# Four edits to a graph attention and expert kernel: one-hots on ScalarE, three row buffers, heads in the order K Q V, third tile prepared by VectorE

## What was changed

- **project_nodes**: three row buffers in place of two; the products lie in memory of `G[1]`; the part of `flag_windows` behind the reduction over partitions becomes `place_windows` and goes to the end of VectorE's program.
- **sum_edges**: ScalarE makes the one-hots, as relu(1 - |target - number|), one Abs per tile and one Relu for 7 or 6 tiles, a unit ahead; VectorE keeps the transposed one-hots.
- **project_heads**: the matrices go in the order K, Q, V; lengths and scaling of a tile follow in its own step; heads of the tile before are transposed ahead of V. VectorE divides the third tile's rows and takes their statistics ahead of the loop; GpSimd did the dividing.
- **attend**: the first head is staged in two pieces of columns; K_lo comes behind the first maxima.

```diff
-        row = [sb(f"row{b}", [P, ROW]) for b in range(2)]
+        row = [sb(f"row{b}", [P, ROW]) for b in range(ROWS)]
...
+        def place_windows(dve, step):
+            dve.wait_ge(extremes_reduced, 1)
             step(nc.vector.tensor_scalar(bad[:, 0:1], outside_all[:, 0:1], float(P - 1), None, ALU.is_gt))
...
                 step(nc.vector.tensor_scalar(wide_range[:, :], bound_all[0:1, H:H + 1], RANGE, None, ALU.is_gt))
+                place_windows(dve, step)
...
                 def early(p, u):
...
-                    dve.wait_ge(summed, through(p, u, ONEHOTS))
+                    dve.wait_ge(scored, through(p, u, ONEHOTS))
                     nc.vector.tensor_scalar(onehot_T[o][:, 0:nt * ne], targets_row[b][:, 0:nt * ne], numbers_of(window[b][:, :]),
                                             None, ALU.is_equal).then_inc(onehots_ready, 1)
-                    for t0 in range(0, nt, ONEHOT_TILES):
-                        t1 = min(t0 + ONEHOT_TILES, nt)
-                        nc.vector.tensor_tensor(
-                            onehot[o][0:ne, t0:t1, :],
...
+                def onehots(p, u, k):
+                    o, (_, ne), g, (t0, t1) = u % ONEHOTS, sizes(u), ORDER[u], onehot_tiles(u)[k]
+                    if k == 0:
+                        act.wait_ge(summed, through(p, u, ONEHOTS))
+                    if u == 0 and k == 0:
+                        act.wait_ge(relative_moved, p + 1)
+                    for t in range(t0, t1):
+                        last = nc.scalar.activation(onehot[o][0:ne, t, :], iota_row[0:ne, :], ACT.Abs,
+                                                    bias=relative[0:ne, g * TG + t:g * TG + t + 1], scale=-1.0)
+                    last.then_inc(onehot_steps, 1)
+                    act.wait_ge(onehot_steps, onehot_step(p, u, k) + 1)
+                    nc.scalar.activation(onehot[o][0:ne, t0:t1, :], onehot[o][0:ne, t0:t1, :], ACT.Relu,
+                                         bias=1.0, scale=-1.0).then_inc(onehot_steps, 1)
+
                 def one_pass(p):
+                    for k in range(len(onehot_tiles(0))):
+                        onehots(p, 0, k)
                     for u in range(GROUPS):
                         for k in range(len(parts(u))):
                             exponentials(p, u, k)
+                            if u + 1 < GROUPS and k < len(onehot_tiles(u + 1)):
+                                onehots(p, u + 1, k)
...
+        MATRICES = (1, 2, 0)
...
                 def results(t, b):
-                    act.wait_ge(projected, 3 * t + 1)
+                    for m in range(2):
+                        act.wait_ge(projected, 3 * t + m + 1)
+                        nc.scalar.activation(square[b][m][:, :], psP[b][m + 1][:, :], ACT.Square).then_inc(squared, 1)
+
+                def values(t, b):
+                    act.wait_ge(projected, 3 * t + 3)
                     nc.scalar.activation(V[:, bass.ds(t, 1), :].rearrange("p o d -> p (o d)"), psP[b][0][:, :], ACT.Copy).then_inc(v_read, 1)
...
-                        if not (first and b == 0):
-                            lengths(t - 1, 1 - b)
                         results(t, b)
+                        lengths(t, b)
+                        values(t, b)
...
                 def pair(j, first, last):
                     for b in range(2):
                         t = 2 * j + b
+                        if first and b == 0:
+                            root_of(t + 2, b)
+                        elif not last:
+                            prepare(t + 2, b)
                         if not last:
-                            prepare(t + 2, b)
                             norm(t + 2, b)
                         if not (first and b == 0):
-                            scale(t - 1, 1 - b)
+                            store(t - 1, 1 - b)
+                        scale(t, b)
                         if not last:
                             low_part(t + 2, b)
-                        if not (first and b == 0):
-                            store(t - 1, 1 - b)
...
                 dve.wait_ge(sums_loaded[1], 16)
                 invert_sums(*S_PARTS[1])
+                rows_of(2, 0)
+                low_part(1, 1)
...
+                    for k, m in enumerate(MATRICES):
                         if first and b == 0:
-                            pe.wait_ge(w_lo_ready, m + 1)
-                        if first and b == 0 and m == 2:
+                            pe.wait_ge(w_lo_ready, k + 1)
+                        if k == 2 and first and b == 0:
                             transpose(1, 1)
-                        if not first and m == 2:
+                        elif k == 2:
+                            transpose_heads(t - 1, 1 - b)
+                        if m == 2 and not first:
                             pe.wait_ge(stored, 2 * t - 2)
...
-                nc.scalar.activation(Q[0][rows, :], QT[rows, 0, :], ACT.Copy).then_inc(first_staged, 1)
-                nc.scalar.activation(K_hi[0][rows, :], KT[rows, 0, :], ACT.Copy).then_inc(first_staged, 1)
-                nc.scalar.activation(K_hi[0][others, :], KT[rows, 0, :], ACT.Copy).then_inc(first_staged, 1)
+                for q0, q1 in FIRST_COLUMNS:
+                    nc.scalar.activation(Q[0][rows, q0:q1], QT[rows, 0, q0:q1], ACT.Copy).then_inc(first_staged, 1)
+                    nc.scalar.activation(K_hi[0][rows, q0:q1], KT[rows, 0, q0:q1], ACT.Copy).then_inc(first_staged, 1)
+                    nc.scalar.activation(K_hi[0][others, q0:q1], KT[rows, 0, q0:q1], ACT.Copy).then_inc(first_staged, 1)
```

## The computation

```python
def gnn(x, src, dst, Ws, Wb, a_w, a_b):            # on layernorm(x)
    for h in range(8):
        Wx = x @ Ws[h] + Wb[h]
        s = Wx[dst] @ a_w[h, :64] + Wx[src] @ a_w[h, 64:] + a_b[h]
        alpha = segment_softmax(leaky_relu(s, 0.2), dst)
        outs.append(segment_sum(alpha[:, None] * Wx[src], dst, n))
x = x + gnn(layernorm(x))
def ffn(x):                                        # on layernorm(x)
    hx = layernorm(x) * ln_g + ln_b
    q, k, v = heads(hx @ Wq), heads(hx @ Wk), heads(hx @ Wv)
    q, k = l2norm(q) * 8 * qn_g, l2norm(k) * 8 * kn_g
    y = merge(softmax(causal(q @ k.T / 8)) @ v) @ Wo
    gate = softmax(y @ gate_W + gate_b)
    return sum(gate[:, e] * (gelu(y @ W1[e] + b1[e]) @ W2[e] + b2[e]) for e in range(8))
x = x + ffn(layernorm(x))
```

## Baseline

| stretch, us | stage | PE | VectorE | ScalarE | GpSimd | PE clock |
|---|---|---|---|---|---|---|
| 0 to 71 | project_nodes | 46.5 | 49.6 | 22.7 | 3.5 | 0.92 |
| 71 to 88 | gathers ahead, stage change | 0 | 0.2 | 0 | 7.9 | 0.50 |
| 88 to 298 | sum_edges | 171.4 | 159.1 | 7.6 | 150.3 | 0.87 |
| 298 to 327 | project_heads, first tiles | 11.9 | 17.6 | 12.6 | 3.3 | 0.69 |
| 327 to 432 | project_heads, the rest | 93.0 | 63.1 | 36.9 | 11.6 | 0.94 |
| 432 to 620 | attend | 177.7 | 114.9 | 91.4 | 90.9 | 0.95 |
| 620 to 923 | end of attend, combine_heads, run_experts | 287.1 | 104.6 | 92.7 | 89.7 | 0.98 |

### One profiled run, no edit

How to read it: one execution, slowest core, us unless ns; L and a number is a source line. 1 busy time by engine, 2 the same in 40 slices (tenths; PEclk the granted TensorE clock), 3 DMA queues, 4 the chain that set the end, 5 groups by cost and what they waited for, 6 DMA issues and landing times. The chain is left out here.

```text
span 923.2 us, 12062 instructions
## 1 busy us (share of the span) xinstructions
PE 787.6 (85%) x4089; PEld 631.5 (68%) x4089; DVE 509.0 (55%) x949; ACT 263.7 (29%) x521; POOL 357.2 (39%) x364
## 2 busy tenths in 40 slices
PE   4860799798796588995899999997899999999998
PEld 3640577677685366784577777775787888888886
DVE  5780787787785646666745556655425333222233
ACT  3320000000000433343344444443433122333221
POOL 1004777777772012102554554420204134442242
PEclk9985788889899779997799999999899999999999
DMA  8415899888985200001000000001203011101003
GB/s 187 176 62 140 249 290 284 289 289 257 308 241 170 92 1 1 0 1 45 1 1 16 16 16 6 10 16 30 93 0 94 1 47 47 40 6 45 0 1 111
DMA packets 53057, 84.83 MB, mean 92 GB/s; under 512 B 22875, under 2 KB 26971, under 8 KB 53008
## 3 DMA queue, kind: packets, MB, share of 16 engines
q0 software_dynamic: 12512, 41.61, 14.9%
q1 hardware_dynamic: 35102, 38.56, 12.9%
q10 hardware_dynamic: 5394, 4.03, 1.5%
HBM read 72.32 MB, written 11.87 MB: 91 GB/s over the span
## 5 line engine op out<-in xcount | busy, mean ns | idle before, releaser
L1927 DVE SCALAR_TENSOR_TENSOR X<-psum,gates,X 128x512 f32<-128x512 f32 x80 | 60.1, 751 | 145.5 <-PE psum L1959 145.5
L154 POOL DMA_INDIRECT G<-source_table,sources x109 | 110.8, 1016 | 41.4 <-issue 39.5
L941 PE MATMUL psum<-G,onehot 128*128 128x260 f32 x468 | 116.3, 412 | 9.7 <-DVE G L867 9.7
L941 PEld LDWEIGHTS psum<-G,onehot 128*128 128x128 f32 x468 | 95.2, 206 | 28.2 <-DVE G L867 12.1
L1846 POOL TENSOR_TENSOR hid_lo<-hid,hid_hi 128x1024 fp32r<-128x1024 f32 (+1 forms) x24 | 48.4, 2029 | 134.9 <-ACT hid_hi L1879 134.9
L1562 PE MATMUL psum<-Qs,K_hi 128*128 128x256 f32 (+3 forms) x176 | 88.8, 508 | 3.0 <-ACT PT L1427 2.7
L1463 DVE TENSOR_REDUCE part_max<-psum 128x1 f32<-128x512 f32 (+1 forms) x112 | 60.8, 579 | 38.2 <-PE psum L1543 33.0
L1578 PE MATMUL psum<-w_stage,Vs 128*128 128x512 f32 (+1 forms) x192 | 73.8, 481 | 0.1
L1876 ACT ACTIVATE hid<-psum,b_col 128x512 f32<-128x512 f32 (+1 forms) x48 | 29.5, 614 | 147.5 <-PE psum L1946 134.2
L867 DVE TENSOR_TENSOR G<-G 128x512 f32<-128x512 f32 x109 | 68.1, 690 | 0.9 <-ACT G L909 0.9
L1427 ACT ACTIVATE w_stage<-psum 128x512 f32<-128x512 f32 (+1 forms) x96 | 43.7, 471 | 57.2 <-PE psum L1563 56.9
(11 more groups left out here) (265 smaller groups left out, 1713.2 us busy)
## 6 DMA issues: line engine op xcount, KB each, us to landing
w_stage<-in_L_ffn_W_dram SPq DMA_DIRECT2D x16, 512.0 KB, 4.7
targets_row<-target_table SPq DMA_DIRECT2D x12, 416.0 KB, 7.7
held<-sums SPq DMA_DIRECT2D x13, 260.0 KB
sums<-flush SPq DMA_DIRECT2D x13, 260.0 KB, 4.1
source_table<-row SPq DMA_DIRECT2D x10, 260.0 KB, 2.1
sums<-zeros ACTq DMA_DIRECT2D x1, 2600.0 KB, 9.7
QT<-inverse_row SPq DMA_DIRECT2D x7, 320.0 KB, 3.6
out_dram<-X SPq DMA_DIRECT2D x4, 512.0 KB
```

The costliest lines, as they stand in the source:

```text
L154: nc.gpsimd.indirect_dma_start(G[0:ne, t, :], None, source_table, bass.IndirectOffsetOnAxis(ap=sources[0:ne, n:n + 1], axis=0)).then_inc(g ...
L941: last = nc.tensor.matmul(psN[b][i], onehot[o][0:ne, t, :], G[b][0:ne, t, i * HALF:(i + 1) * HALF], start=(t == 0), stop=(t == nt - 1))
L1927: nc.vector.scalar_tensor_tensor(X[:, t, :], psE[t % NO][:, :], gates[:, t, bass.ds(e, 1)], X[:, t, :], ALU.mult, ALU.add).then_inc(mixed, 1)
```

## On the chip

The edit saved 3.1% of the run time.

| | median, us | range, us | runs |
|---|---|---|---|
| before | 927.25 | 925.98 to 928.05 | 6 |
| changed | 897.99 | 896.88 to 901.77 | 6 |

The ratio is 0.9691 (95% interval 0.9671 to 0.9711): 28.7 us of 927.25 by the ratio, 29.3 us between the medians. The two profiled executions, 924.97 and 898.57 us, are 26.4 us apart; the execution profiled before was itself 2.3 us under its median and the one profiled after 0.6 us over its own, so that 2.9 us of the gain are in no row.

The account below looks back on a forecast made before the run. Each stage has its own limit: VectorE for nodes, GpSimd's gathers for edges, PE for heads. 5.5 + 2 + 17 + 0.3, about 25 us of 927.75, less 1 us for new waits; predicted 903.5 us, 8 in 10 between 897 and 912.

Parts of the forecast that it names:

- Node stage: Node stage: a third row buffer removes about 2.55 us of VectorE idling, window work moves beside GpSimd's gathers; together 5.5 us.
- Heads, third tile: Heads stage: VectorE preparing the third tile ahead saves about 5.6 us of PE's 6.72 us wait, plus 2.5 us low clock.
- Heads, order K Q V: Heads stage: lengths under V's matmuls remove 2.48 us waiting, 1.3 us slow clock, 1.9 us smaller waits; 2.5 to 4 at end.
- smaller waits: Heads stage: PE's smaller waits, 1.9 us, go when K and Q are projected ahead of V.
- The end: End of heads stage: store and scale chain on VectorE still outlasts V, so a gain of 2.5 to 4 us.
- Edge stage: Edge stage: GpSimd's gathers slow about 11 us beside VectorE; moving the one-hots, a fifth of VectorE's work, gains 2 us.
- ScalarE as the strongest way to fail: Edge stage: ScalarE's small activations come late ahead of an exponential, delaying each of 26 parts 1 us or more; some 930 us.
- Attention in pieces: Attention start: two column pieces let PE begin 2 us earlier, but VectorE's maxima pace what follows; gain 0.3 us.
- 1 us taken off for new waits: Whole kernel: 1 us subtracted from the summed gain of about 25 us for new waits.

## Review

### Why the time fell by 29 us, and what the forecast got right and wrong

The main cause is the stage that projects the heads. Put back as it was, alone, it made the kernel 916.95 us instead of 897.99, 19.0 of the 29.3 us. TensorE is that stage's limit: in the changed kernel it worked 82.0 of the last 84.7 us. Its waits went: 6.72 us for the normalized rows of the third tile became 1.39, 2.48 us for scaled heads in the loop became none, 4.20 us for the last scaled heads became 1.47. And with the waits went the slow matmuls behind them: from the third tile to the end of the stage the granted clock was 1.00, which is 2.4 GHz, where it was 0.94 before. Two edits did it. VectorE prepares the third tile ahead of its loop, and K and Q are projected ahead of V, so that their lengths are taken and scaled while V's matmuls run. With the third tile alone prepared as before the kernel took 904.53 us; by the lengths of the stage the order is worth 12.2 us and the third tile 6.0.

The forecast was 903.5 us, between 897 and 912, from 927.75; measured were 897.99, just inside the lower end. The direction and the stages were right, and most sizes were too small. Differences in time are between medians, unless the ratios are named. Point by point:

- **Node stage, forecast 5.5 us: right.** With two row buffers and the window work in the middle again, and nothing else put back, the kernel took 904.25 us, 6.3 more. In the trace the third row buffer turned a wait of 3.31 us into the usual 0.76, and the second half of the window work, 2.5 us with 0.55 us of waiting ahead of it, moved beside GpSimd's gathers, which then began 5.8 us earlier. Neither half was put back by itself.
- **Heads, third tile, forecast 5.6 us of waiting and 2.5 us of slow clock: right in kind, a little large.** With GpSimd dividing this tile's rows and VectorE preparing it inside the loop, as before, the kernel took 904.53 us, 6.5 more by the medians and 8.2 by the ratios; in the trace it was 4.2 us of waiting (5.58 as against 1.39) and some 2 us of matmuls at 1.2 GHz. The forecast had a wait of about 1 us left over, which was 1.39, and it didn't see that the order alone shortens this wait by 1.4 us. Behind the 5.58 us without work the granted clock was 0.50, which is 1.2 GHz, and four matmuls took 2.05 us; once it was back at 1.00 four took 1.08. On this the Trainium skill, page "TensorE: Matmul & The Clock Gate", section "What's actually happening", says that the array goes to 1.2 GHz when it has been idle and to 2.4 GHz when it has been busy. The trace agrees for this wait. A wait doesn't always bring the low clock: behind the same 4.20 us at the end of the stage four transposes took 1.05 us in the kernel before and 0.66 us in the changed kernel with only this stage put back.
- **Heads, order K Q V, forecast 9 us: undersized.** The forecast's terms were the wait of 2.48 us, 1.3 us of slow clock behind it, 1.9 us of smaller waits and 2.5 to 4 us at the end. The stage lengths give 12.2 us (132.4 us with the stage as it was, 120.2 with the order alone). Two steps fell short. The forecast let a wait of some 2 us for the last part of the sums stay and counted nothing for the wait for the third tile: the first fell from 1.76 to 0.39 us (0.39 to 0.99 in the kernels with the new order), the second from 6.97 to 5.58, 2.8 us together. And the slow clock was undersized: with the old order the granted clock was 0.50 for 5.5 us behind the wait of 2.48 us, where matmuls take about twice their time (2.06 us for four as against 1.09), which costs an estimated 2.7 us and not 1.3. The smaller waits were 1.4 us, a little less than counted. The end was right: 4.20 us became 1.47, a gain of 2.7, and the scaling on VectorE still outlasts V's matmuls there.
- **Edge stage, forecast 2 us: the mechanism was right, the size wrong.** GpSimd's gathers set the stage's length, not VectorE's queue. The forecast shared out the gathers' 11 us of slowdown by VectorE's busy time, a fifth to the one-hots. Measured were 3.7 us between the traces, and 2.9 us by the medians and 4.8 by the ratios with the one-hots put back on VectorE, where the ranges of the times overlap. The traces are clearer: the 149 gathers summed to 150.3 and 150.8 us with the one-hots on VectorE, and to 145.6 to 147.4 us in five traces without. The share was some two fifths, by these sums: the one-hots hurt a gather more than an average microsecond of VectorE. Gathers that ran beside one-hots alone took 1.23 us in the mean (7 of them, 0.94 to 1.33), and those beside the four operations on the logits, which last 0.2 us each and partly read PSUM, 0.95. The Trainium skill, page "GPSIMD Engine Reference", section "1. Specifications", says that GpSimd's way to SBUF is shared with VectorE and contended when VectorE's instruction has two SBUF inputs. The overlaps agree with that: beside reductions of the same length, with one input, a gather took 0.948 us (6 of them). The time of the kernel with 61 such reductions added doesn't decide it, as it rose by 25 us for another reason, told below.
- **ScalarE as the strongest way to fail: it did not happen.** The forecast's worst case was that its small operations come late ahead of an exponential. Its 157 Abs took 48 us and waited for nothing, VectorE waited 1.2 us in all for exponentials, before 0.9, and the edge stage still has a single table load of 1.28 us. The Trainium skill, page "ScalarE: Activation LUTs", section "Table sets: the hidden batching unit", says that cheap functions such as abs and relu are in every set; the trace agrees.
- **Attention in pieces, forecast a gain of 0.3 us: wrong.** With the first head staged in whole rows again the kernel took 898.01 us, the same. TensorE started 1.9 us earlier in the stage, but all of it was gone by the first keys' matmul, 11.55 us into the stage as against 11.51: in between TensorE waits for VectorE, whose maxima and whose K_lo operation of 1.48 us, moved behind them, end no sooner than before. In the traces with pieces attention and what follows took 2 us more in the mean (493.6 as against 491.6 us); the timed runs don't show it, and what of that is real stays open.
- **1 us taken off for new waits: not needed.** In the heads TensorE met no new wait over 0.5 us: the 1.39 us and the 0.90 us there are what is left of 6.72 and 1.76. In attention its waits in the first 18 us grew (1.37 us from 0.30, 3.55 from 2.88), which cancelled its earlier start and cost nothing more there.

The terms of the forecast add up to 904.0 us (927.75 less 24.8, plus 1), and it said 903.5. It foresaw a gain of 23.8 us by these terms, and 29.3 were measured. Of the 5.5 us between them, 2.0 are the heads (19.0 for 17; by the stage lengths 18.2, the order 3 more and the third tile 2 less than forecast), 0.8 the node stage (6.3 for 5.5), 0.9 the one-hots (2.9 for 2) and 1 the allowance for new waits, less 0.3 for attention. The other 1.1 us are what the parts put back one by one leave of 29.3 (28.2), within the uncertainty of the runs.

### What to carry to other kernels

Where one engine sets a stage's time, list its waits in that stage, say for each what would have to be ready earlier, and count the matmuls that run at the low clock behind it as part of that wait. Work off the limiting engine is still not free if it slows that engine: here 27 us of one-hots on an engine with slack cost GpSimd's gathers some 4 us in the traces. Starting a stage earlier brings nothing if an operation moved out of the way lands ahead of the next thing that is waited for, as K_lo did here.

### What was not expected of the hardware

- **A gather can be held for a whole run of weightings.** With 61 reductions added to VectorE the kernel took 922.96 us, 25 more, because 7 gathers took 3.94 to 4.69 us instead of 0.95. Each began 0.4 to 1.2 us into a run of seven weightings that read two inputs from SBUF, and ended 0.8 us behind its end. In the traces of the other kernels no gather took more than 1.5 us, and the delays follow a pattern, in these traces as in this one apart from the seven: a gather that began in the first 0.6 us of a run of two or more weightings ended 1.5 us behind the run's start, one that began 0.63 to 1.17 us into it 2.1 us behind, and a later one took 0.94 or 0.95 us. With a weighting every 0.62 us in such a run, that is 0.25 us behind the end of a weighting, as if the gather waited for the weighting in progress and then got in. The long ones came with runs of 4.29 us, where seven weightings took 4.38 us when a gather got in. Why a gather sometimes doesn't get in stays open: three others in the same kernel began 0.41 to 0.42 us into a run of seven, as three of the held ones did, and took 1.08 us.
- **Independent work on an engine with slack can cost as much as the whole change gained.** The 61 reductions were read by nothing, and VectorE was not the limit of the stage. GpSimd's busy time in the stage rose from 146.2 to 169.6 us with the same 149 gathers; only the durations of single gathers show that seven of them took all of it, though not why.
